# Clamps of the exponents split between two engines, statistics of x and one mix moved, first front reordered

**Trace summary.** How to read it: one execution, slowest core, us unless ns; L and a number is a source line. 1 busy time by engine, 2 the same in 40 slices (tenths; PEclk the granted TensorE clock), 3 DMA queues, 4 the chain that set the end, 5 groups by cost and what they waited for, 6 DMA issues and landing times. The chain is left out here.

```text
span 485.1 us, 5980 instructions
## 1 busy us (share of the span) xinstructions
PE 453.3 (93%) x2030; PEld 354.0 (73%) x2030; DVE 379.3 (78%) x795; ACT 249.9 (52%) x406; POOL 170.5 (35%) x135
## 2 busy tenths in 40 slices
PE   8879779899989999899989999899989998999996
PEld 8657665588658885688648885688648884778885
DVE  4897977779978798869977898969977897958123
ACT  1037256754667165824676164924676275826500
POOL 1625331526261345125261345125261345014010
PEclk9989899999999999999999999999999999999999
DMA  6940010002001010012001110010001000010001
GB/s 221 388 152 2 0 43 1 0 2 86 2 0 44 24 64 0 1 44 88 0 0 45 45 44 0 0 45 0 1 0 43 2 1 1 0 44 1 23 22 44
DMA packets 15952, 18.49 MB, mean 38 GB/s; under 512 B 1066, under 2 KB 13618, under 8 KB 15922
## 3 DMA queue, kind: packets, MB, share of 16 engines
q1 hardware_dynamic: 14522, 17.05, 9.9%
q10 hardware_dynamic: 1400, 1.07, 0.8%
HBM read 13.92 MB, written 4.19 MB: 37 GB/s over the span
## 5 line engine op out<-in xcount | busy, mean ns | idle before, releaser
L362 PE MATMUL pair<-wcv_sb,kk 128*128 128x256 f32 x512 | 114.3, 379 | 0.0
L362 PEld LDWEIGHTS pair<-wcv_sb,kk 128*128 128x128 f32 x512 | 96.7, 190 | 12.8
L340 PE MATMUL pair<-xck_hi,wck_hi 128*128 128x512 f32 x128 | 56.4, 440 | 12.7 <-ACT kk L515 11.9
L474 ACT ACTIVATE h<-pair,vec 128x512 f32<-128x512 f32 x16 | 11.6, 775 | 92.5 <-PE pair L262 92.5
L979 POOL TENSOR_SCALAR work<-work,decay 128x512 f32<-128x512 f32 x16 | 33.7, 2104 | 52.7 <-DVE work L724 52.7
L344 PE MATMUL pair<-xck_lo,wck_hi 128*128 128x512 f32 x128 | 50.3, 393 | 0.0
L341 PE MATMUL pair<-xck_hi,wck_lo 128*128 128x512 f32 x128 | 50.1, 391 | 0.0
L515 ACT ACTIVATE kk<-pair 128x512 f32<-128x512 f32 x64 | 37.9, 592 | 15.0 <-PE pair L344 13.4
L958 POOL TENSOR_TENSOR x<-x,bias_bc 128x1024 f32<-128x1024 f32 x8 | 18.8, 2356 | 70.1 <-DVE rwkv L771 70.1
L340 PEld LDWEIGHTS pair<-xck_hi,wck_hi 128*128 128x128 f32 x128 | 24.1, 188 | 21.8 <-ACT kk L515 15.3
L519 ACT ACTIVATE kk<-kk 128x512 f32<-128x512 f32 x64 | 38.9, 635 | 0.8
(11 more groups left out here) (113 smaller groups left out, 907.5 us busy)
## 6 DMA issues: line engine op xcount, KB each, us to landing
xt<-in_xt_dram SPq DMA_DIRECT2D x8, 512.0 KB, 3.8
x<-in_x_dram SPq DMA_DIRECT2D x8, 512.0 KB, 4.9
out_dram<-xs SPq DMA_DIRECT2D x16, 256.0 KB, 2.1
work<-in_ffn_w_dram ACTq DMA_DIRECT2D x4, 256.0 KB, 4.0
work<-in_ffn_w_dram SPq DMA_DIRECT2D x4, 256.0 KB, 4.2
kk<-in_wck_dram SPq DMA_DIRECT2D x1, 1024.0 KB, 9.2
wcv_sb<-in_wcv_dram SPq DMA_DIRECT2D x1, 1024.0 KB, 10.7
wk_sb<-in_wk_dram SPq DMA_DIRECT2D x1, 256.0 KB, 7.5
```

What stands on the lines that cost most here:

```text
L340: nc.tensor.matmul(key_bank(n), wck_hi[:, h, cols], xck_hi[:, h, :], start=h == 0, stop=False)
L362: last = nc.tensor.matmul(bank_of("kv", e, i)[:, t % TB * C:(t % TB + 1) * C], kk[:, n, tok:tok + P], wcv_sb[:, n, :], start=n == 0, stop= ...
```

**Starting point.**

| what | before |
|---|---|
| time, median of 3 runs (lowest to highest) | 487.48 us (487.41 to 489.28) |
| the profiled execution's own time | 487.3 us |
| its span in the profile | 485.1 us |
| PE busy | 453.3 us, 93% of the span |
| DVE busy | 379.3 us, 78% |
| ACT busy | 249.9 us, 52% |
| POOL busy | 170.5 us, 35% |

**Computes.**

```python
def adapters(x):                       # 8 of 32 adapters, chosen by ids
    return einsum('k,kod,bsd->bso', weights, W[ids], x) + einsum('k,ko->o', weights, b[ids])

x = x + 0.5 * adapters(norm(x))
h0 = norm(x)                           # the block's own input
h = layernorm(h0, ln1_g, ln1_b); hh = time_shift(h)
k, v = mix(h, hh, tm_k) @ Wk.T, mix(h, hh, tm_v) @ Wv.T
sr = sigmoid(mix(h, hh, tm_r) @ Wr.T)
# wkv, step by step over the tokens, w = -exp(time_decay), u = time_first
p = max(pp, u + kt); y = (e^(pp-p) aa + e^(u+kt-p) vt) / (e^(pp-p) bb + e^(u+kt-p))
p2 = max(pp + w, kt); aa = e^(pp+w-p2) aa + e^(kt-p2) vt; bb = e^(pp+w-p2) bb + e^(kt-p2); pp = p2
a = h0 + (sr * y) @ Wo.T
h = layernorm(a, ln2_g, ln2_b); hh = time_shift(h)
kv = square(relu(mix(h, hh, cm_k) @ Wck.T)) @ Wcv.T      # Wck is 1024 x 256
x = x + a + sigmoid(mix(h, hh, cm_r) @ Wcr.T) * kv
x = x + 0.5 * adapters(norm(x))
```

**Patch.**

- The clamp `min(q + w, 0)` of the first 128 channels moves from GpSimd to ScalarE, written as `Relu(-(q + w))`, whose sign the exponential then turns; that of the other 128 channels stays on GpSimd.
- VectorE takes the statistics of x (batch f + 1) behind the second addition and in front of the attention's output addition, no longer in front of the mixes of batch f; GpSimd takes their inverse root behind the clamps.
- The mix for r goes behind the exponents' scans.
- Ahead of the loop: x is loaded before xt; the bias product comes first and ScalarE copies it out; VectorE adds the bias to batch 0 itself; the first addition and its statistics alternate by halves; batch 1's first addition, its statistics and its normalisation move back to behind batch 0's recurrence; the low half of Wck is made in two parts; ScalarE scales Wcv ahead of h2.
- In the loop step 0, TensorE does four keys ahead of `turn_x1` and two between it and `front_k`.

```diff
--- before.py
+++ after.py
@@ -217,8 +217,8 @@
             load_adapters(sp, range(0, K, 2))
+            load_x(0)
             load_xt(0)
-            load_x(0)
             load_xt(1)
@@ -280,15 +280,15 @@
                 warm(3, 36)
+                pe.wait_ge(s_gate_rows, 1)
+                pe.wait_ge(s_bias_sel, 16 * K)
+                nc.tensor.matmul(pair[0][:, 0, 0:C], gate_rows[:, :], bias_sel[:, :], start=True, stop=True).then_inc(s_bias_ps, 1)
                 pe.wait_ge(s_ffn_acc, K)
...
                 last.then_inc(s_ffn_ps, 1)
-                pe.wait_ge(s_gate_rows, 1)
-                pe.wait_ge(s_bias_sel, 16 * K)
-                nc.tensor.matmul(pair[0][:, 0, 0:C], gate_rows[:, :], bias_sel[:, :], start=True, stop=True).then_inc(s_bias_ps, 1)
@@ -330,7 +330,7 @@
                 if e == 0:
-                    pe.wait_ge(s_wck_lo, 1)
+                    pe.wait_ge(s_wck_lo, CH)
                 for n in numbers:
@@ -394,7 +394,7 @@
             pe.wait_ge(q_done, 2)
-            warm(2, 45)
+            warm(2, 47)
             output_product(0)
@@ -402,17 +402,22 @@
                 f = e + 1
-                channel_keys(e, (0, 1, 2))
+
+                early = (0, 1, 2) if has(e - 1) else (0, 1, 2, 3)
+                late = (5, 6, 7) if has(e - 1) else (6, 7)
+                channel_keys(e, early)
                 if has(f):
                     turn_x1(f)
-                channel_keys(e, (3,))
                 if has(e - 1):
+                    channel_keys(e, (3,))
                     turn_x2(e - 1)
-                channel_keys(e, (4,))
+                    channel_keys(e, (4,))
+                else:
+                    channel_keys(e, (4, 5))
                 if has(f):
...
                     front_v(f)
-                channel_keys(e, (5, 6, 7))
+                channel_keys(e, late)
                 if has(f):
@@ -447,6 +452,8 @@
             def setup_first():
+                act.wait_ge(s_bias_ps, 1)
+                nc.scalar.activation(bias_bc[:, :], pair[0][:, 0, 0:C], ACT.Copy).then_inc(s_bias, 1)
                 act.wait_ge(s_ffn_ps, 1)
@@ -510,7 +517,7 @@
                 if n == 0:
-                    act.wait_ge(*((kv_ps, 2 * (e - 1) + 2) if e > 0 else (s_wck_lo, 1)))
+                    act.wait_ge(*((kv_ps, 2 * (e - 1) + 2) if e > 0 else (s_wck_lo, CH)))
                 act.wait_ge(kk_ps, HB * e + n + 1)
@@ -552,11 +559,15 @@
                 act.wait_ge(q_done, 2 * f + h + 1)
-                nc.scalar.activation(eb_v[:, h, 0:T], q[:, h, 0:T], ACT.Relu, bias=decay[:, h:h + 1]).then_inc(rect, 1)
+                last = nc.scalar.activation(eb_v[:, h, 0:T], q[:, h, 0:T], ACT.Relu, bias=decay[:, h:h + 1])
+                if h < CH - 1:
+                    last = nc.scalar.activation(eb_s[:, h, 0:T], q[:, h, 0:T], ACT.Relu, bias=growth[:, h:h + 1], scale=-1.0)
+                last.then_inc(rect, 1)
                 act.wait_ge(rect, 2 * f + h + 1)
                 nc.scalar.activation(eb_v[:, h, 0:T], eb_v[:, h, 0:T], ACT.Exp, scale=-1.0)
-                act.wait_ge(low_done, 2 * f + h + 1)
-                nc.scalar.activation(eb_s[:, h, 0:T], eb_s[:, h, 0:T], ACT.Exp).then_inc(eb_done, 1)
+                if h == CH - 1:
+                    act.wait_ge(low_done, f + 1)
+                nc.scalar.activation(eb_s[:, h, 0:T], eb_s[:, h, 0:T], ACT.Exp, scale=-1.0 if h < CH - 1 else 1.0).then_inc(eb_done, 1)
@@ -577,11 +588,11 @@
             residual_of(0)
+            setup_wcv()
             h2_of(0)
...
             past_cr(0)
-            setup_wcv()
             for e in range(B):
@@ -675,7 +686,10 @@
                 dve.wait_ge(rstd_done["x"], b + 1)
-                dve.wait_ge(xb_done, b + 1)
+                if b == 0:
+                    dve.wait_ge(xb_first, 1)
+                else:
+                    dve.wait_ge(xb_done, b)
                 for i in part:
@@ -683,15 +697,16 @@
-            def stats_x1(b):
-                for t in range(NT):
-                    if t % TB == 0:
-                        dve.wait_ge(x1_done, 2 * b + t // TB + 1)
-                    last = tile_stats("x1", x1[b % X1], t)
-                last.then_inc(bn_done["x1"], 1)
-                if b > 0:
-                    dve.wait_ge(shift1_done, b)
-                aggregate("x1", b)
+            def stats_x1(b, part=range(BANKS)):
+                for i in part:
+                    dve.wait_ge(x1_done, 2 * b + i + 1)
+                    for t in range(i * TB, (i + 1) * TB):
+                        last = tile_stats("x1", x1[b % X1], t)
+                if BANKS - 1 in part:
+                    last.then_inc(bn_done["x1"], 1)
+                    if b > 0:
+                        dve.wait_ge(shift1_done, b)
+                    aggregate("x1", b)
@@ -708,12 +723,18 @@
                     nc.vector.tensor_tensor(xr[:, c, :], h1[:, c, 1:PAD], h1[:, c, 0:T], ALU.subtract).then_inc(d1_done, 1)
-                for m, dst, free, done in (("tm_k", xk, kp_ps, xk_done), ("tm_v", xv, vp_ps, xv_done), ("tm_r", xr, r_ps, xr_done)):
-                    for c in range(CH):
-                        dve.wait_ge(d1_done, 2 * f + c + 1)
-                        if f > 0 and c == 0:
-                            dve.wait_ge(free, 2 * f)
-                        nc.vector.scalar_tensor_tensor(dst[:, c, :], xr[:, c, :], V[m][:, c:c + 1], h1[:, c, 0:T], ALU.mult, ALU.add).then_inc(done, 1)
+                mix_with("tm_k", xk, f, kp_ps, xk_done)
+                mix_with("tm_v", xv, f, vp_ps, xv_done)
+
+            def mix_with(m, dst, f, free, done):
+                for c in range(CH):
+                    dve.wait_ge(d1_done, 2 * f + c + 1)
+                    if f > 0 and c == 0:
+                        dve.wait_ge(free, 2 * f)
+                    nc.vector.scalar_tensor_tensor(dst[:, c, :], xr[:, c, :], V[m][:, c:c + 1], h1[:, c, 0:T], ALU.mult, ALU.add).then_inc(done, 1)
+
+            def mix_r(f):
+                mix_with("tm_r", xr, f, r_ps, xr_done)
@@ -796,9 +817,9 @@
-            def key_weight_rest():
+            def key_weight_rest(h):
                 dve.wait_ge(s_wck_hi, 1)
-                nc.vector.tensor_tensor(wck_lo[:, :, :], wck_raw, wck_hi[:, :, :].bitcast(F32), ALU.subtract).then_inc(s_wck_lo, 1)
+                nc.vector.tensor_tensor(wck_lo[:, h, :], wck_raw[:, h, :], wck_hi[:, h, :].bitcast(F32), ALU.subtract).then_inc(s_wck_lo, 1)
@@ -846,46 +867,51 @@
-            def bias_row():
-                dve.wait_ge(s_bias_ps, 1)
-                nc.vector.tensor_copy(bias_bc[:, :], pair[0][:, 0, 0:C]).then_inc(s_bias, 1)
+            def bias_to_first():
+                dve.wait_ge(s_bias, 1)
+                nc.vector.tensor_tensor(x1[0][:, :, :], x1[0][:, :, :],
+                                        bias_bc[:, :].rearrange("p (a c) -> p a c", a=1).broadcast_to([P, NT, C]), ALU.add).then_inc(xb_first, 1)
...
             stats_x(0)
-            bias_row()
+            bias_to_first()
+            add_first(0, (0,))
+            stats_x1(0, (0,))
+            add_first(0, (1,))
+            stats_x1(0, (1,))
+            norm_first(0)
             stats_x(1)
-            add_first(0)
-            stats_x1(0)
-            norm_first(0)
-            add_first(1)
             mixes(0)
...
             wkv_exponents(0)
+            mix_r(0)
             wkv_states(0)
...
             wkv_gated(0)
-            stats_x1(1)
-            key_weight_rest()
+            add_first(1)
             add_output(0)
-            norm_first(1)
+            key_weight_rest(0)
             norm_output(0)
+            key_weight_rest(1)
+            stats_x1(1, (0,))
             mix_ck(0)
             key_input_rest(0)
+            stats_x1(1, (1,))
             mix_cr(0)
+            norm_first(1)
             for e in range(B):
...
                     value_stats(e - 1, 1)
-                if has(f + 1):
-                    stats_x(f + 1)
                 if has(f):
...
                     wkv_exponents(f)
+                    mix_r(f)
                     wkv_states(f)
@@ -895,6 +921,8 @@
                     add_second(e - 1, 1)
+                if has(f + 1):
+                    stats_x(f + 1)
                 if has(f):
@@ -976,7 +1004,8 @@
                     pool.wait_ge(q_done, 2 * f + h + 1)
-                    nc.gpsimd.tensor_scalar(eb_s[:, h, 0:T], q[:, h, 0:T], decay[:, h:h + 1], 0.0, ALU.add, ALU.min).then_inc(low_done, 1)
+                    if h == CH - 1:
+                        nc.gpsimd.tensor_scalar(eb_s[:, h, 0:T], q[:, h, 0:T], decay[:, h:h + 1], 0.0, ALU.add, ALU.min).then_inc(low_done, 1)
                     nc.gpsimd.tensor_scalar(e_v[:, h, 0:T], q[:, h, 0:T], lowest[:, h:h + 1], None, ALU.max).then_inc(held_done, 1)
@@ -993,29 +1022,25 @@
             mix_constants()
+            inverse_x(0)
+            first_inverses(0)
+            inverse_x(1)
             pool.wait_ge(s_bias, 1)
-            inverse_x(0)
-            bias_to_x(0)
```

(19 more changed lines are left out.)

**Effect.** Change in run time: -3.7%.

| what | before | after |
|---|---|---|
| time, median (lowest to highest) | 487.45 us (487.39 to 489.28) | 470.47 us (468.02 to 470.85) |
| ratio, 95% interval | | 0.9632 (0.9593 to 0.9672) |
| profiled execution's own time, span | 487.3, 485.1 us | 470.55, 468.8 us |
| ahead of the loop (key 0 of step 0 starts at) | 69.33 us | 70.08 us |
| step 0 | 51.36 us | 49.74 us |

The last four rows are differences between the starts of the first key products in the timeline. The kernel is 17 us faster, and the spans of the two profiled executions differ by 16.3 us: 0.75 us lost ahead of the loop, 1.6 us won in step 0, 15.4 us in steps 1 to 6.

What follows compares the result with a forecast made beforehand. TensorE was taken as the loop's limit, nearly always busy with two regular waits, and the part ahead of the loop as one chain. 4.5 + 2 + 13, about 19.5 us, from 487.5 gave 468 us, range 462 to 476.

Steps and rivals of the forecast that it cites:

- the term ahead of the loop: Ahead of the loop, all one chain: the output product of batch 0 starts near 50.4 us instead of 54.9, 4.5 us.
- key 7's wait: Loop steps with a next batch: TensorE's 1.6 us wait ends with the first clamp on ScalarE, 1.7 us for each of six.
- The statistics of x: In the loop: taking their 2.0 us from in front of the mixes removes the k product's wait, 0.55 us in six steps.
- The mix for r: In the loop: no longer standing before the exponents, it lets them come 0.6 us earlier.
- Step 0: Loop step 0: turn delayed by one key, but batch 1's recurrence, which bound the output product, about 1.9 us shorter: 2 us.
- the output product of batch 0 starts near 50.4 us instead of 54.9: Ahead of the loop: mixes start about 2 us earlier, mix for r and clamps give about 2.4 us more.
- the term for the mix for r and the clamps: Ahead of the loop, before batch 0's output product: mix for r and clamps give about 2.4 us.

**Why the prediction was right in its sum and wrong in some of its terms.**

The forecast was 468 us (462 to 476), made of 13 us in steps 1 to 6, 2 us in step 0 and 4.5 us ahead of the loop. The kernel took 470.47 us. By the profiled executions the terms were 15.4, 1.6 and -0.75 us: the term ahead of the loop failed, and the loop gave more than it was credited with. That the sum came out near is in part luck: 5.25 us missing ahead of the loop stand against 2.4 us more in the loop.

**The main cause of the gain: key 7's wait.** The forecast said that TensorE, the limit of the loop, waits 1.6 us in each step because key 7 needs the bank that ScalarE empties behind an exponential that GpSimd's clamps hold up, and that the split of the clamps ends this, worth 1.7 us a step. That is what happened. With nothing but the split of the clamps the kernel before took 472.86 us instead of 487.09, 14 of the 17 us; the wait is gone from steps 1 to 6, and steps 1 to 5 last 52.4 us instead of 54.3, 1.9 us less. It is more than the wait's 1.59 us because TensorE's products, which start 0.23 us apart in an unbroken run, took 1.85 us longer over the place of the wait.

**The statistics of x.** Said to be worth 0.55 us in six steps, the wait ahead of the k product. With the statistics, and GpSimd's inverse root and bias addition behind them, put back in front of the mixes the kernel took 474.57 us; five steps were 0.85 us longer, 4.3 us. The sixth of these waits stands in step 0. That a wait costs 0.3 us more than its length fits what was read at key 7. The statistics cost nothing where they stand now, since VectorE idled 3.77 us there. With the clamps' 11.1 us in six steps (322.49 to 311.40 us) this is the loop's 15.4 us.

**The mix for r.** The forecast credited it with exponents 0.6 us earlier. They came 0.3 us earlier, and the mix, which reads two tensors from SBUF, now runs beside GpSimd's clamp, which takes 2.45 us instead of 2.01. With the mix alone put back the kernel took 470.15 us: worth nothing.

**Step 0** was forecast to be 2 us shorter and was 1.6 us shorter. With the clamps alone it was 2.5 us shorter, so the rest of the change, the other order of its keys among it, takes 0.8 us off that; no run took that part alone.

**The failed step: "the output product of batch 0 starts near 50.4 us instead of 54.9".** It started at 56.1 us. The chain was followed rightly up to the normalisation, which starts 2.0 us earlier. The forecast had no term for mixes for k that last longer than before, nor for a product behind them below full clock. Both came. GpSimd's bias addition for batch 1, moved behind the statistics of batch 1, falls on the second mix for k: 2.83 us instead of 0.74. TensorE had 8 fillers there, which before, at a granted clock of 0.65 to 0.78, lasted 3.58 us and covered the time; now they lasted 1.95 us, 3.9 us of idle time followed, the granted clock fell to 0.50, and the k product took 6.45 us instead of 3.67. With more fillers alone the product took 3.67 us and the kernel 468.14 us; with the addition held back behind the mixes as well, the mix took 0.74 us and the kernel 466.10 us. In that kernel the k product starts at 30.3 us, the output product at 52.1, still 1.7 us behind the forecast. Of these, 0.7 us are a later normalisation in that execution. Another 0.7 us are the term for the mix for r and the clamps, put at 2.4 us: the stretch from the k product to the output product takes 21.82 us there and 23.56 in the kernel before, 1.7 us less.

The Trainium skill, "SBUF — State Buffer", section "Who interferes with whom", says that a VectorE operation with two SBUF inputs contends with a GpSimd operation that reads SBUF, that the ports they share are an exclusive lock, and that the order of issue decides which of them blocks. For the bias addition the trace agrees: the mix issued at about 28.8 us ended at 31.6, behind the addition's end at 31.1. For the clamp it doesn't quite: the second half of the mix for r (to 239.2 us) ended 0.8 us ahead of the clamp (240.0), and both were 0.44 us longer than alone. The measurement decides: this operation with one tensor cost the mix less than its own length.

**Without the split, the rest of the change is slower than the kernel before:** 493.0 against 487.2 us with both clamps put back on GpSimd. The forecast had no such interaction. In the profiled execution of that kernel (497.84 us, the longest of six) the wait ahead of key 7 is 1.86 us instead of 1.59, and behind it the granted clock falls in four steps of six, 1.6 us each, where in the profiled execution of the kernel before it stayed at 1.00 through these steps. But of the 10.7 us between these two executions' spans only 3.9 stand in steps 1 to 6; 1.7 stand in step 0 and 5.2 ahead of the loop, where in this execution the first adapter product ran at a granted clock of 0.50. How much of this the 493.0 us of the shorter executions contain isn't shown, and that the mix beside GpSimd's operations is what lengthens the wait wasn't tried by itself. So what the split is worth is read from the split alone, and not from this run.

**What to carry to other kernels.**

Follow a regular wait of the limiting engine through every queue it passes: here the idle time stood on TensorE, its releaser was ScalarE, and the cause was an operation of GpSimd that stood behind two others in its queue. When an operation of VectorE or GpSimd is moved, look at what the other of the two does at the new time, and take the operation's duration from there. A stretch that gets shorter can cost as much as it wins if the fillers in it were counted for its old length.

**What was not expected of the hardware.**

- One VectorE operation of 128x512 with two SBUF inputs took 2.83 us beside a GpSimd addition of two tensors, 0.74 us alone; beside a GpSimd operation with one tensor 1.18 us.
- Idle time of 3.9 us on TensorE was followed by a granted clock of 0.50 and a product of 6.45 us instead of 3.67. Waits of 1.59 us (1.46 to 1.62 over the steps) left the clock at 1.00 in steps 1 to 6 of the kernel before; with waits of 1.86 us, and both clamps on GpSimd, it fell in four steps of six and each of these was 1.6 us longer. The Trainium skill, "TensorE: Matmul & The Clock Gate", section "HAM oscillation — how this bites in real kernels", tells of a kernel whose waits let the clock fall again in each tile; the runs here agree where a wait was 3.9 us long, and in four of six steps where it was 1.86 us.
